# Top-64 search: threshold steps reordered, rank settling on the vector engine, next scores moved at the head of the cycle

### What does this kernel compute?

```python
DIM, NHEAD, TOPK = (128, 16, 64)
attn = jnp.einsum('bhqd,bhkd->bhqk', q, k) / math.sqrt(DK)      # 16 heads, 2048 x 2048 each
dense = jnp.einsum('bhqk,bhkd->bhqd', jax.nn.softmax(attn, axis=-1), v)
_, idx = jax.lax.top_k(attn, TOPK)
keep = jnp.zeros((M, T), bool).at[jnp.arange(M)[:, None], idx.reshape(M, TOPK)].set(True)
attn_sp = jnp.where(keep, attn, jnp.float32(-1000000000.0))
sparse = jnp.einsum('bhqk,bhkd->bhqd', jax.nn.softmax(attn_sp, axis=-1), v)
out = gate * dense + (1.0 - gate) * sparse
```

### What was edited?

VectorE copies the next tile's scores at the head of its cycle instead of after the eight maxima. POOL does `step1` of a tile before `step2` of the tile before it. The settling of ranks goes from POOL to VectorE, as fourteen operations per eight tiles, two in a cycle, and the buffers of ranks kept go from three to two.

```diff
-    RING, GROUP, KEPT, LISTS, DEPTH = 4, 8, 3, 8, 16
+    RING, GROUP, KEPT, LISTS, DEPTH = 4, 8, 2, 8, 16
     PART = T // LISTS
+    STEPS = 14
...
+            def settle(g, n):
+
+                gs, e, b = slice(GROUP * g, GROUP * g + GROUP), top[g % KEPT], STEPS * g
+                if n == 0:
+                    dve.wait_ge(settled, b)
+                    op = dve.tensor_scalar(depth[:], c2[:, gs], -0.5, float(TOPK) - T / 2, ALU.mult, ALU.add)
+                elif n == 1:
+                    dve.wait_ge(settled, b + 1)
+                    op = dve.tensor_tensor(hot[:], ranks[:].unsqueeze(1).to_broadcast([P, GROUP, DEPTH]),
+                                           depth[:].unsqueeze(2).to_broadcast([P, GROUP, DEPTH]), ALU.is_equal)
+                elif n == 2:
+                    dve.wait_ge(settled, b + 2)
+                    dve.wait_ge(sorted_, 3 * GROUP * (g + 1))
+                    op = dve.tensor_tensor(pick[:], e[:], hot[:], ALU.mult)
...
+                    dve.wait_ge(settled, b + 13)
+                    op = dve.tensor_scalar(thr[:, gs], above[:], 0.5, None, ALU.mult)
+                op.then_inc(settled, 1)
+
             move(0)
-            for t in range(H1 * NT + 4):
+            for t in range(H1 * NT + GROUP + 4):
                 near, done = t - 3, t - 4
-                if done >= 0:
+                g, n = (t - GROUP - 4) // GROUP, 2 * ((t - GROUP - 4) % GROUP)
+                if t + 1 < H1 * NT:
+                    move(t + 1)
+                if 0 <= done < H1 * NT:
                     limit(done)
                     rank(done, 0)
-                for n in range(LISTS):
+                for j in range(LISTS):
                     if 0 <= near < H1 * NT:
-                        largest(near, n)
-                    if n == 2 and done >= 0:
+                        largest(near, j)
+                    if j == 1 and g >= 0 and n < STEPS:
+                        settle(g, n)
+                    if j == 2 and 0 <= done < H1 * NT:
                         drop(done)
-                if t + 1 < H1 * NT:
-                    move(t + 1)
-                if done >= 0:
-                    rank(done, 1)
+                    if j == 5 and g >= 0 and n < STEPS:
+                        settle(g, n + 1)
+                    if j == 6 and 0 <= done < H1 * NT:
+                        rank(done, 1)
...
             def step1(t):
                 i = t % NT
-                if t:
-                    pool.wait_ge(t2_ready, t)
+                if t >= 2:
+                    pool.wait_ge(t2_ready, t - 1)
                 pool.wait_ge(c0_done, t + 1)
...
             def step2(t):
 
                 i = t % NT
-                pool.wait_ge(t1_ready, t + 1)
+                pool.wait_ge(t1_ready, min(t + 2, H1 * NT))
+                if t:
+                    pool.wait_ge(t2_ready, t)
                 pool.wait_ge(c1_done, t + 1)
...
-            def settle(g, n):
...
-            for t in range(H1 * NT + GROUP + 5):
+            for t in range(H1 * NT + 1):
                 if t % NT == 0:
                     pool.sem_clear(chain)
                     count[0] = 0
-                if 1 <= t <= H1 * NT:
-                    step2(t - 1)
                 if t < H1 * NT:
                     step1(t)
-                if t >= GROUP + 5:
-                    settle((t - GROUP - 5) // GROUP, (t - GROUP - 5) % GROUP)
+                if t:
+                    step2(t - 1)
```

More of the change, by code:

```diff
@@ L987, in find_thresholds @@
         minus1, u, over, den, inv, cross = (tb(f"f_{n}", [P, 1]) for n in ("minus1", "u", "over", "den", "inv", "cross"))
-        depth, sure = tb("f_depth", [P, GROUP]), tb("f_sure", [P, GROUP])
+        depth, sure, at, above, edge = (tb(f"f_{n}", [P, GROUP]) for n in ("depth", "sure", "at", "above", "edge"))
         block = search.enter_context(nc.Block())
@@ L1135, in limit @@
                 if t % GROUP == 0 and g >= KEPT:
-                    dve.wait_ge(settled, g - KEPT + 1)
+                    dve.wait_ge(settled, STEPS * (g - KEPT + 1))
                 dve.wait_ge(near_read, LISTS * t + LISTS)
@@ L1149, in drop @@
                 dve.match_replace(cand[t % 2][:], top[t // GROUP % KEPT][:, t % GROUP, 0:8], cand[t % 2][:], NEG).then_inc(sorted_, 1)
+            def settle(g, n):
[11 more added lines that the diff above has]
+                    op = dve.tensor_tensor(pick[:], e[:], hot[:], ALU.mult)
+                elif n == 3:
+                    op = dve.tensor_tensor(edge[:], hot[:, :, 0], nt0[:, gs], ALU.mult)
+                elif n == 4:
+                    dve.wait_ge(settled, b + 3)
+                    op = dve.reduce_sum(at[:], pick[:], AX_X)
+                elif n == 5:
+                    op = dve.reduce_sum(sure[:], hot[:], AX_X)
+                elif n == 6:
+                    dve.wait_ge(settled, b + 5)
+                    op = dve.tensor_tensor(pick[:, :, 1:DEPTH], e[:, :, 0:DEPTH - 1], hot[:, :, 1:DEPTH], ALU.mult)
+                elif n == 7:
+                    dve.wait_ge(bounded, GROUP * (g + 1))
+                    op = dve.tensor_tensor(depth[:], at[:], bound[g % KEPT][:], ALU.is_ge)
+                elif n == 8:
+                    dve.wait_ge(settled, b + 7)
+                    op = dve.reduce_sum(above[:], pick[:, :, 1:DEPTH], AX_X)
+                elif n == 9:
+                    dve.wait_ge(settled, b + 8)
+                    op = dve.tensor_tensor(sure[:], sure[:], depth[:], ALU.mult)
+                elif n == 10:
+                    dve.wait_ge(settled, b + 9)
+                    op = dve.tensor_tensor(above[:], above[:], edge[:], ALU.subtract)
+                elif n == 11:
+                    dve.wait_ge(settled, b + 10)
+                    op = dve.tensor_scalar(sd0[:, gs], sure[:], -1.0, 1.0, ALU.mult, ALU.add)
+                elif n == 12:
+                    dve.wait_ge(settled, b + 11)
+                    op = dve.tensor_tensor(above[:], above[:], at[:], ALU.add)
+                else:
+                    dve.wait_ge(settled, b + 13)
+                    op = dve.tensor_scalar(thr[:, gs], above[:], 0.5, None, ALU.mult)
+                op.then_inc(settled, 1)
@@ L1184, in two @@
                 do(pool.tensor_scalar(out, a, x, y, f, g))
-            def total(t):
-                for n in (8, 4, 2, 1):
-                    tt(t[:, :, 0:n], t[:, :, 0:n], t[:, :, n:2 * n], ALU.add)
             def step1(t):
                 i = t % NT
-                if t:
-                    pool.wait_ge(t2_ready, t)
+                if t >= 2:
+                    pool.wait_ge(t2_ready, t - 1)
                 pool.wait_ge(c0_done, t + 1)
```

### What did one profiled run look like?

How to read it: one execution, slowest core, us unless ns; L and a number is a source line. 1 busy time by engine, 2 the same in 40 slices (tenths; PEclk the granted TensorE clock), 3 DMA queues, 4 the chain that set the end, 5 groups by cost and what they waited for, 6 DMA issues and landing times. The chain is left out here.

```text
span 5082.1 us, 60136 instructions
## 1 busy us (share of the span) xinstructions
PE 3843.8 (76%) x15994; PEld 1840.8 (36%) x16202; DVE 2872.7 (57%) x6694; ACT 2503.1 (49%) x3647; POOL 1408.2 (28%) x4500
## 2 busy tenths in 40 slices
PE   6999999899974666666666666666106999999978
PEld 4577777655541222222222222222002333333344
DVE  3221221244455777767777767776787666666635
ACT  1222222211125777777777777777004555555531
POOL 0000000000024666666666666666100000000000
PEclk7555555599976888888888888888558999999988
DMA  0000000000005300000000000000000000000000
GB/s 15 4 1 0 0 0 0 1 14 11 11 31 66 82 0 1 0 0 0 0 0 0 0 0 0 0 0 1 0 0 25 15 14 14 14 14 14 7 10 22
DMA packets 24342, 49.64 MB, mean 10 GB/s; under 512 B 6144, under 2 KB 13872, under 8 KB 24080
## 3 DMA queue, kind: packets, MB, share of 16 engines
q1 hardware_dynamic: 24208, 48.24, 4.1%
HBM read 34.20 MB, written 14.02 MB: 9 GB/s over the span
## 5 line engine op out<-in xcount | busy, mean ns | idle before, releaser
L1130 DVE MAX8 f_cand<-banks 128x8 f32<-128x256 f32 x2048 | 726.6, 416 | 594.9 <-PE banks L1013 568.6
L1617 DVE SCALAR_TENSOR_TENSOR b_em<-banks,b_e 128x512 f32<-128x512 f32 x1024 | 650.4, 683 | 332.9 <-ACT b_e L1557 202.7
L1034 PE MATMUL banks<-f_s,f_reject 128*128 128x512 bf16 x996 | 351.8, 486 | 639.1 <-ACT f_s L1085 637.2
L1557 ACT ACTIVATE b_e<-banks 128x512 f32<-128x512 f32 x1024 | 536.8, 605 | 451.9 <-PE banks L1471 352.6
L1079 ACT ACTIVATE f_unused<-f_s,f_b1s 128x2048 bf16<-128x2048 f32 x256 | 512.5, 2002 | 443.8 <-POOL f_b1s L1198 443.8
L1013 PE MATMUL banks<-f_k,f_q 128*128 (+1 forms) x2003 | 649.2, 479 | 61.8 <-DMA f_k<-parts_k 49.2
L1122 DVE TENSOR_SCALAR_CACHE_REDUCE f_s<-banks 128x2048 f32<-128x2048 f32 x256 | 581.9, 2273 | 35.8 <-PE banks L1013 35.8
L1071 ACT ACTIVATE f_unused<-f_s,nt 128x2048 bf16<-128x2048 f32 x256 | 508.4, 1986 | 50.6 <-DVE f_s L1122 50.6
L1085 ACT ACTIVATE f_s<-f_s,nt 128x2048 bf16<-128x2048 f32 x256 | 508.4, 1986 | 2.1 <-POOL nt L1214 2.1
L1494 PE MATMUL banks<-b_e,b_v 128*32 128x512 f32 x2048 | 490.6, 598 | 0.0
L1495 PE MATMUL banks<-b_em,b_v 128*32 128x512 f32 x2048 | 490.6, 598 | 0.0
(11 more groups left out here) (344 smaller groups left out, 6268.5 us busy)
## 6 DMA issues: line engine op xcount, KB each, us to landing
f_q<-parts_q SPq DMA_DIRECT2D x36, 128.0 KB
f_k<-parts_k SPq DMA_DIRECT2D x36, 128.0 KB
stacks_q<-f_q SPq DMA_DIRECT2D x4, 1152.0 KB
stacks_k<-f_k SPq DMA_DIRECT2D x4, 1152.0 KB
b_km<-stacks_k SPq DMA_DIRECT2D x16, 288.0 KB
b_q<-stacks_q SPq DMA_DIRECT2D x16, 288.0 KB
b_kt<-stacks_k SPq DMA_DIRECT2D x16, 288.0 KB
e_gu<-in_w_gu SPq DMA_DIRECT2D x17, 184.0 KB, 2.2
```

The lines of the kernel that those rows point to most:

```text
L1130: dve.max(cand[t % 2][:, 8 * n:8 * n + 8], ps[:, NB + n // 2, (n % 2) * PART:(n % 2 + 1) * PART]).then_inc(near_read, 1)
L1557: act.activation(e[j % KEPT][:], ps[:, M_BANK[j % BATCH]], ACT.Exp).then_inc(exp_done, 1)
L1617: dve.scalar_tensor_tensor(out=em[j % KEPT][:], in0=ps[:, T_BANK[j % BATCH]], scalar=0.0, in1=e[j % KEPT][:], op0=ALU.is_ge, op1=ALU.mult) ...
```

### What were the times without the change?

| what | us |
|---|---|
| time, median of three runs (lowest, highest) | 5086.46 (5063.51, 5087.27) |
| the profiled execution: its time, its span | 5083.8, 5082.1 |
| busy in the span: PE, DVE, ACT, POOL | 3843.8, 2872.7, 2503.1, 1408.2 |
| `largest` (L1130), 2048 times: busy, idle before | 726.6, 594.9 |
| `move` (L1122), 256 times: busy, idle before | 581.9, 35.8 |
| stretch 2600 to 2700 us: busy of PE, DVE, ACT, POOL | 62.05, 69.98, 77.25, 66.04 |

### Faster or slower?

Change in run time: +11.9%.

The changed kernel takes 5685.9 us (median of four runs, 5654.62 to 5694.78) against 5082.82 us for the kernel before (median of four). The ratio is 1.1193, with a 95% interval of 1.1142 to 1.1245: slower by 12%. The profiled execution took 5654.62 us, with a span of 5652.9 us. The kernel before has two groups of times on record, 4999.58 to 5022.73 us and 5063.51 to 5087.27 us, with its profiled execution in the second, so a difference of 1.5% between two sets of runs shows nothing by itself.

A forecast was written before the change was run, and what follows sets the result against it. The prediction took VectorE and TensorE taking turns to bound the search: 5.8 us plus 0.35 and 3.8 us, about 9.95 us a tile, +560 us over 256 tiles. It forecast 5650 us, between 5430 and 5850 us.

The forecast's parts named there:

- The loop: Search stage: copy at VectorE's head needs TensorE's last-filled scores; near-bank refills await maxima behind it; 2.2 us more a tile.
- TensorE filled while VectorE copied: Search stage before the change: claimed overlap of TensorE's filling with VectorE's copy, which taking turns would replace; no separate size.
- VectorE's turn: Search cycle: maxima, copy and ranks 5.47 us, plus settling estimated at 0.35 us a tile; 5.8 us.
- TensorE's turn: Search cycle: last reject matmul with hand-over 0.35 us, then twelve matmuls, 2.8 us quick or 5.2 slow, 3.8 taken.
- The sum: Search stage: both turns give about 9.95 us a tile, 2.2 more than before; times 256, +560 us.
- The hidden gain: ScalarE's wait for POOL's first threshold, 443.8 us or 1.73 a tile, removed but hidden behind the new loop.
- The strongest other way: Search stage: copy still overlaps TensorE's filling, 1.73 us a tile returns whole, kernel about 4640 us; chance of faster 0.04.

### Why was the prediction right?

The forecast was 5650 us, slower, on the ground that a copy at the head of VectorE's cycle makes VectorE and TensorE take turns. The kernel took 5685.9 us, and this is the main cause. With the copy put back behind the maxima and the rest of the change kept, the kernel took 4619.65 us and a tile 5.98 us, against 10.17 us with the copy at the head. With nothing changed but the copy's place, the kernel before went from 5022.73 to 5685.8 us.

- **The loop.** The copy needs the tile's scores, which TensorE fills after the near banks of the tile in hand, and the buffer that it overwrites, which TensorE reads for those same near banks. VectorE's maxima empty the near banks, and stand behind the copy. So every copy waits for a whole burst of TensorE, and every burst for the last maximum: VectorE's wait before its copies rose from 35.8 to 1181.2 us, and its wait before the maxima fell from 594.9 to 7.7 us. The Trainium skill ("PSUM — Partial Sum Buffer", Engine vs sequencer instructions) says that VectorE's queue is strictly first in, first out, and that matmuls start and complete in program order. The trace agrees for VectorE: in one tile of the changed kernel the maxima, with full banks, start at 3008.51 us, only after the copy that began at 3006.08.
- **What was lost.** The prediction said that before the change TensorE filled while VectorE copied. The trace of the kernel before does not show that: over some 240 tiles, TensorE's sign and score matmuls ran beside 0.2 of 550 us of copies. They ran beside 440 of 684 us of VectorE's maxima, and beside none in the changed kernel. The change lost the overlap of burst and maxima. The sum did not rest on that half of the sentence: it only added up the two turns.
- **VectorE's turn** was put at 5.8 us, 0.35 of it for settling. Tile time less mean wait gives 10.17 - 4.53 = 5.64 us (the wait of 27.12 us before the very first copy left out of the mean). The settling operations last as long as estimated (six of 0.26 to 0.28 us and eight of 0.15 us per eight tiles, 0.35 us a tile), but the turn is only 0.21 us shorter in the kernel without them. An operation starts before the one ahead of it has ended: one of 0.15 us that starts at 3009.17 us is followed by the next maximum at 3009.23.
- **TensorE's turn** was put at 4.15 us (0.35 for the last reject matmul and hand-over, for which no row was named, and 3.8 for twelve matmuls). The mean wait is 4.53 us, so this term was too small by 0.38 us. In one tile the hand-over takes 0.45 us and the twelve matmuls 4.05 us. The 3.8 us was right for the kernel before, whose bursts took 3.77 us on average over the 180 tiles with complete records, 79 of them less than 3.2 us. The changed kernel has no such quick burst (mean 4.05 us, shortest 3.95); the granted clock was 0.78 of full speed (2600 to 2700 us) where it had been 0.85.
- **The sum** of the two was 9.95 us, measured 10.17. The errors of the two terms have opposite signs, so the sum (0.22 us off) came closer than TensorE's term (0.38 us off), which is luck. The search took 612 us more and the kernel 603 us more by the medians, where 560 were forecast.
- **The hidden gain.** The prediction held that a wait of ScalarE for POOL of 1.73 us a tile would vanish and be worth nothing behind the new loop. It did vanish (443.8 to 3.2 us). With the copy at the head, the kernel took 5685.9 us (10.17 us a tile) with the two other parts of the change and 5685.8 us (10.18) without them: nothing, as far as these runs can tell. By the ratios to the kernel before, 1.1193 and 1.1318, they differ by 1.1%, less than the kernel before's own times do. With the copy in its old place the two parts together give 8% (ratio 0.9191, interval 0.911 to 0.9273). How much of it is POOL's order and how much the settling taken off POOL was not tried.
- **The strongest other way**, that ScalarE's lost time comes back whole and the kernel ends at 4640 us, did not come about; its size was right, for the kernel with the copy put back took 4619.65 us.

### What carries over to other kernels?

When an operation is moved ahead in an in-order queue, ask what it waits for, and what stands behind it that the same producer needs. Here the copy waited for a burst that could not start until the work behind the copy was done, and an overlap of two engines became a chain. The trace of the kernel before nearly gives the price: the whole turn of the engine whose order changed plus the producer's burst, 9.95 us against 10.17 measured. What it did not give is that the burst itself would take longer (4.05 instead of 3.77 us), at a lower granted clock. To see which work overlaps before the change, lay the two engines' timelines side by side.

The place is graded, not all or nothing. The copy between the fourth and the fifth maximum gave 8.30 us a tile, TensorE's order turned round (the next scores ahead of the near banks) gave 8.86 us, each in one execution, against 10.17 us at the head and 5.98 us behind the maxima. And parts of one change are to be timed apart: two that give 8% were worth nothing that could be seen beside the third.

### What did the runs show of the hardware that was not expected?

With the copy at the head, VectorE's turn was 0.21 us shorter without the settling operations, and the tile took the same time, 10.18 against 10.17 us. TensorE took the difference back: its granted clock from 2600 to 2700 us was 0.66 instead of 0.78 of full speed, and the mean of a reject matmul 605 instead of 509 ns. Over the whole program the clock was 0.723 to 0.727 in four executions without the settling operations and 0.767 to 0.773 in five with them. In both kernels TensorE stood idle for 3.27 us before the first reject matmul, in one tile of each trace. So here a shorter turn of one engine was lost to the clock of the other. Why the clock was granted less there is not settled by these runs, and whether the two kernels ran on one chip is not known.

For the same sixteen matmuls a tile the granted clock from 2600 to 2700 us was 0.93 at 5.98 us a tile, 0.85 at 7.77, 0.80 at 8.30, 0.72 at 8.86, 0.78 at 10.17 and 0.66 at 10.18: the tile time alone does not tell it. The quicker matmuls are not what limits the kernel that took 4619.65 us: ScalarE was busy there for 99.93 of 100 us.
